# Mamba scan in an AdaLN kernel: decays as differences of running sums, read back per step from DRAM

## The chip, the cores and the metric

The kernel runs on one core of one Trainium2 chip. The metric is device time in microseconds (us), from three runs of the kernel before. TensorE (PE) does the matmuls into eight PSUM banks, ScalarE (ACT) activations and copies, VectorE (DVE) and GpSimd (POOL) elementwise work, SyncE (SP) issues the DMAs. The engines run their own queues in program order and wait for each other by semaphores.

## The reference

Two layers, each with a mixer and a mixture of experts; the change touches the mixer of layer 0 alone, a Mamba-2 scan over 4 sequences of 256 positions, 64 heads of 64 channels in 8 groups that share B and C (state size 128):

```
x, Bm, Cm = silu(causal_conv4(h @ [Wx, WB, WC]))
dt = softplus(h @ Wdt + dt_bias);  dA = exp(dt * A),  A = -exp(A_log)
state_t = dA_t * state_{t-1} + dt_t * x_t * B_t        # per head, 64 x 128
y_t     = state_t . C_t + D * x_t
out     = rmsnorm(y * silu(h @ Wz)) @ Wout
```

Written out, y_t is a sum over s <= t of (C_t . B_s) * exp(la_{s+1} + ... + la_t) * dt_s * x_s with la = dt * A. The kernel builds that matrix of decays block by block.

## The kernel before, in words

The program is a row of blocks with a barrier between them. The set-up block (L322 to L494) loads, normalises, transposes and computes `dt` and `la`. The Mamba block (L525 to L913) has 32 steps: `i // 4` is the group of 8 heads, `i % 4` the sequence. The order of every engine's work is written out by hand, step by step; the next step's projections are spread among this step's scan.

In a step a sequence's 256 positions are two chunks of 128. **TensorE**: five `project` calls for step i+1 (12 matmuls of 256 columns each, three for each product since operands are split in a high and a low part), `x_rows` (x transposed), the products C.B (L632, L633), `half_decay` and four `decays` (two 512-column matmuls each: a constant triangle times rows that POOL has made, which gives the sums of `la` between two positions), `out_proj` of step i-1, the off-diagonal block through a state at the chunk's edge (L649), the scan itself (L661) and `square_rows`. **ScalarE**: `tap`, `xtok` copies (L736), `exps` (exp from PSUM to `ebuf` in SBUF, L703), `squares`, `silu`, `gate`, and once for each group `split_hi` (L288), which splits the next group's weights. **VectorE**: `conv_rest` (six operations each, L842), `gm` (C.B under the causal mask, L896), `masked` (`ebuf` times `gm`, both in SBUF, L855), the off-block's two operations (L909, L872), `scan_out`, `out_sum`. **GpSimd**: `decay_rows` (the rows of `la`, 8 operations in a step, L770), `scaled`, `gated`, `square_sum`, and `split_lo` once for each group.

SP loads the next group's weights, `load_group(g)`, as soon as `split_lo(g - 1)` has freed the raw buffer, which happens at steps 1, 5, 9 and so on, some three steps before they are split at the end of step 4(g - 1):

```python
for g in range(1, GROUPS):
    sp.wait_ge(pool_wlo, NW * g)
    load_group(sp, g)
...
if i % B == 0 and i // B + 1 < GROUPS:
    split_hi(act, i // B + 1)
```

Of the kernel before, what the change touches and what calls it, by code (L numbers as in the profile page):

```python
# [49 lines left out]
ARENA = 23610  # L50
HALVES = 14340
# [6 lines left out]
def build(nc, A, out):  # L58
    with ExitStack() as ctx:
# [21 lines left out]
        tri_gt_r = sb("tri_gt_r", [P, P], F32R)  # L81
# [119 lines left out]
        def load_gate(eng, m):  # L201
# [19 lines left out]
        la = take(2, NT, HEADS)  # L221
        dte = take(B, HEADS)
        ef = take(2, B, HEADS)
# [4 lines left out]
        ebuf = take(2, 4, P)  # L228
        mbuf = take(2, 4, 4, P)
        xtok = take(2, GC)  # L230
        xd = take(2, GC)
        xe = take(GC)
        gm = take(2, 3 * P)
        gt = take(2, XT, S)
        ef_wide = take(GC)
# [3 lines left out]
        ef_t = mod[:, :, S:S + P]  # L239
        off = mod[:, :, S + P:S + 2 * P]  # L240
# [5 lines left out]
        rbuf = takeh(2, 4, 4, P)  # L246
# [15 lines left out]
        la_r = sb("la_r", [P, NT, HEADS], F32R)  # L262
        wdt_r = rbuf[:, 0, 0, :].rearrange("p s (k n) -> p s k n", k=KD)

        (ld_x, ld_const, ld_mod, ld_row, ld_conv, act_cs, dt_chain, act_exp, pe_dt, pe_ef, act_ef,
         dve_setup, pe_cols, act_cols, dve_alog, act_wdt, dve_wdt, ld_a, act_whi, pool_wlo, dve_dw) = (
            sem(n) for n in "ld_x ld_const ld_mod ld_row ld_conv act_cs dt_chain act_exp pe_dt pe_ef act_ef "
            "dve_setup pe_cols act_cols dve_alog act_wdt dve_wdt ld_a act_whi pool_wlo dve_dw".split())
# [53 lines left out]
        with nc.Block() as block:  # L322
            @block.sync
            def _(sp):
# [23 lines left out]
                sp.wait_ge(st_mod, 32)  # L348

            @block.scalar  # L350
            def _(act):
# [16 lines left out]
                act.wait_ge(pe_ef, 1)  # L368
                nc.scalar.activation(ef.rearrange("p a b h -> p (a b h)"), bank[4][:, :], ACT.Exp).then_inc(act_ef, 1)

            @block.gpsimd
            def _(pool):
                norm_pool(pool, 0)
                split_lo(pool, 0)

            @block.tensor
            def _(pe):
# [44 lines left out]
                pe.wait_ge(dve_setup, 1)  # L422
                for b in range(B):
                    nc.tensor.matmul(bank[4][:, b * HEADS:(b + 1) * HEADS], tri_gt, la[:, 0, 2 * b, :],
                                     start=True, stop=True)
                    last = nc.tensor.matmul(bank[4][:, (B + b) * HEADS:(B + b + 1) * HEADS], tri_le,
                                            la[:, 0, 2 * b + 1, :], start=True, stop=True)
                last.then_inc(pe_ef, 1)

            @block.vector  # L430
            def _(dve):
# [5 lines left out]
                nc.vector.tensor_copy(tri_gt_r[:, :], tri_gt)  # L437
# [33 lines left out]
                for odd in (11, 9, 7, 5, 3):  # L471
# [13 lines left out]
                nc.vector.tensor_tensor(la[:, 0], dt, bc(a_log.unsqueeze(1), [P, NT, HEADS]), ALU.mult).then_inc(dt_chain, 1)  # L485
                dve.wait_ge(dt_chain, n + 3)
                nc.vector.tensor_scalar(la[:, 0], la[:, 0], -1.0, -1.0e4, ALU.mult, ALU.max).then_inc(dve_setup, 1)
                dve.wait_ge(dve_setup, 1)
                nc.vector.tensor_copy(la_r[:, :, :], la[:, 0]).then_inc(dve_setup, 1)
                dve.wait_ge(dve_setup, 2)  # L490
                nc.vector.tensor_tensor(la[:, 1], la[:, 0], la_r[:, :, :].bitcast(F32), ALU.subtract).then_inc(dve_setup, 1)
                dve.wait_ge(act_ef, 1)
                nc.vector.tensor_tensor(dte, ef[:, 0], dt.rearrange("p (b c) n -> p b c n", c=2)[:, :, 0, :],
                                        ALU.mult).then_inc(dve_setup, 1)  # L494
# [3 lines left out]
                 "pool_xe pool_r pe_l act_e dve_m pe_y dve_y pe_off dve_off dve_g pool_g pe_ef act_ef act_efw act_sq pool_sq "  # L498
                 "pe_out dve_out pool_w").split()
        q = {n: sem("m_" + n) for n in names}  # L500
        (pe_conv, act_tap, dve_chain, dve_conv, act_xc, pe_gate, act_sg, pe_g, dve_gm, pe_xt, act_xt, pool_xd,
         pool_xe, pool_r, pe_l, act_e, dve_m, pe_y, dve_y, pe_off, dve_off, dve_g, pool_g, pe_eft, act_eft, act_efw, act_sq, pool_sq,
         pe_out, dve_out, pool_w) = (q[n] for n in names)
# [6 lines left out]
        FIRST_L = 3  # L510
# [14 lines left out]
        with nc.Block() as block:  # L525
            @block.sync
            def _(sp):
                for g in range(1, GROUPS):
                    sp.wait_ge(pool_wlo, NW * g)
                    load_group(sp, g)  # L530
                    if g >= 2:
                        sp.wait_ge(pe_out, B * (g - 1))
                        load_out(sp, g)

            @block.tensor
            def _(pe):
# [21 lines left out]
                def x_rows(i, c):  # L558

                    if i and c == 0:  # L560
                        pe.wait_ge(act_e, 4 * i)
                    if i and c == 1:
                        pe.wait_ge(dve_off, i)
# [5 lines left out]
                def half_decay(i):  # L569

                    pe.wait_ge(act_xt, 2 * i + 1)
                    pe.wait_ge(act_efw, i + 1)
                    for m in range(XT):
                        last = nc.tensor.transpose(W0[:, m * P:(m + 1) * P], ef_wide[:, m * P:(m + 1) * P], ident)
                    last.then_inc(pe_eft, 1)

                def decays(u):

                    i, k = u // 4, u % 4
                    pe.wait_ge(pool_r, u + 1)  # L580
                    if k == 0:
                        pe.wait_ge(act_xt, 2 * i + 2)
                    elif k == 1:
                        pe.wait_ge(act_eft, i + 1)
                    else:
                        pe.wait_ge(act_e, u - 1)
                    for s_ in range(2):
                        last = nc.tensor.matmul(work[(FIRST_L + k) % 2][:, :], tri_gt_r[:, :],  # L588
                                                rbuf[:, s_, u % 4].rearrange("p a b -> p (a b)"),
                                                start=s_ == 0, stop=s_ == 1)  # L590
                    last.then_inc(pe_l, 1)

                def out_proj(i):

                    g = i // B
                    if i:
                        pe.wait_ge(dve_out, 2 * i)
                    pe.wait_ge(pool_w, g + 1)
                    pe.wait_ge(pool_g, i + 1)
                    for c in range(2):  # L600
                        for m in range(XT):
                            nc.tensor.matmul(OB[:, c * D:(c + 1) * D], gt[:, i % 2, m, c * P:(c + 1) * P],  # L602
                                             w_out[:, g % 2, m, :], start=m == 0, stop=m == XT - 1)
# [12 lines left out]
                for i in range(STEPS):  # L616
# [7 lines left out]
                    if more:  # L624
                        project(i + 1, 1)

# [7 lines left out]
                    half_decay(i)  # L634
                    decays(4 * i)
# [1402 lines left out]
```

## Time and profile before

| | |
|---|---|
| device time, three runs | 1366.74 us median (1365.78 to 1367.95) |
| span of the profiled execution | 1365.8 us |
| busy: PE, DVE, ACT, POOL | 87%, 70%, 49%, 53% |
| first projection of the Mamba block to its last sum | 67.70 to 739.1 us |

The profiled execution's span stands at the lowest of the three runs, 0.9 us under the median, so that sums against it are 0.9 us low for the median. Busy shares are means over the whole program; inside the Mamba block POOL and PE are both near 90%. A busy PE counts the tail of each matmul, so the time from the start of one group of matmuls to the start of the next says what the group costs.

### The profile page before, as it was taken

How to read it: one execution, taken by the hardware profiler on the slowest of the kernel's cores; microseconds unless marked ns; L12 is line 12 of the kernel's file. 1: busy time of each engine (PE TensorE's matmuls, PEld its weight loads, DVE VectorE, ACT ScalarE, POOL GpSimd, SP SyncE). 2: the span in 40 equal slices, each digit the busy share in tenths (PEclk: the TensorE clock that was granted, in tenths of full speed). 3: DMA queues.
4: the chain of work that ended last, by engine and by line, in shares of the span. 5: the costliest groups of instructions: out<-in, count | busy, mean ns of one | idle time of the engine just before them, and what ended most of it. 6: DMA issues, size and time to landing. Idle time of an engine off the chain costs nothing. (4 is left out here: it accounts for less than half of the span.)

```text
span 1365.8 us, 21618 instructions
## 1 busy us (share of the span) xinstructions
PE 1187.4 (87%) x7721; PEld 1002.9 (73%) x7721; DVE 957.6 (70%) x2040; ACT 672.6 (49%) x1298; POOL 721.4 (53%) x603
## 2 busy tenths in 40 slices
PE   5379989999899999989994789999598999699997
PEld 1268878878787888878873567888487777488886
DVE  3868888888888888888885366553756666455555
ACT  2257676667667577667661323221354444431211
POOL 0368999899998999999885210000413233200001
PEclk9589999999999999999997799999687777799999
DMA  7011001010100101000003502200300000600000
GB/s 263 1 40 40 1 17 40 17 39 1 54 2 16 40 2 54 2 17 1 1 1 92 145 0 64 64 1 1 112 1 1 1 1 1 176 4 1 1 1 31
DMA packets 43409, 46.00 MB, mean 34 GB/s; under 512 B 2455, under 2 KB 36463, under 8 KB 43303
## 3 DMA queue, kind: packets, MB, share of 16 engines
q1 hardware_dynamic: 43303, 44.61, 11.0%
q8 instruction: 63, 1.03, 0.3%
q14 instruction: 43, 0.35, 0.1%
HBM read 43.51 MB, written 1.10 MB: 33 GB/s over the span
## 5 line engine op out<-in xcount | busy, mean ns | idle before, releaser
L187 PE MATMUL bank<-hT_hi,halves 128*128 128x256 f32 (+4 forms) x820 | 273.7, 334 | 25.4 <-DVEq L847 23.4
L188 PE MATMUL bank<-hT_lo,halves 128*128 128x256 f32 (+4 forms) x820 | 256.4, 313 | 0.0
L189 PE MATMUL bank<-hT_hi,halves 128*128 128x256 f32 (+4 forms) x820 | 255.0, 311 | 0.0
L842 DVE SCALAR_TENSOR_TENSOR arena<-bank,arena 128x255 f32<-128x255 f32 (+2 forms) x576 | 232.7, 473 | 13.6 <-ACT arena L680 12.3
L855 DVE TENSOR_TENSOR arena<-arena 128x512 f32<-128x512 f32 x128 | 189.9, 1524 | 45.9 <-ACT arena L703 41.2
L187 PEld LDWEIGHTS bank<-hT_hi,halves 128*128 128x128 f32 (+3 forms) x820 | 155.8, 190 | 53.4 <-DVEq L847 38.2
L188 PEld LDWEIGHTS bank<-hT_lo,halves 128*128 128x128 f32 (+3 forms) x820 | 155.9, 190 | 10.7 <-issue 1.7
L189 PEld LDWEIGHTS bank<-hT_hi,halves 128*128 128x128 f32 (+3 forms) x820 | 155.2, 189 | 11.4 <-issue 2.6
L770 POOL TENSOR_TENSOR halves<-const,la_r 128x512 fp32r<-128x512 f32 x128 | 153.9, 1203 | 11.7 <-POOLq L322 11.7
L770 POOL TENSOR_TENSOR halves<-const,arena 128x512 fp32r<-128x512 f32 x128 | 146.6, 1145 | 0.0
L680 ACT ACTIVATE arena<-bank,arena 128x256 f32<-128x256 f32 x192 | 94.9, 575 | 98.5 <-PE bank L189 98.5
L602 PE MATMUL bank<-arena 128*128 128x256 f32 x512 | 118.0, 384 | 5.8 <-POOL arena L797 5.7
L1561 POOL TENSOR_TENSOR arena<-arena 128x512 f32<-128x512 f32 x48 | 50.1, 1044 | 130.6 <-DVE arena L1674 129.4
L602 PEld LDWEIGHTS bank<-arena 128*128 128x128 f32 x512 | 98.4, 193 | 21.5 <-issue 6.6
L780 POOL TENSOR_TENSOR arena<-arena 128x512 f32<-128x512 f32 x96 | 107.2, 1147 | 11.5 <-ACT arena L736 11.5
L797 POOL TENSOR_TENSOR arena<-arena,h 128x1024 f32<-128x1024 f32 x32 | 76.1, 2378 | 45.9 <-DVE arena L872 45.9
L1870 POOL TENSOR_TENSOR y_acc<-y_acc,mod 128x256 f32<-128x256 f32 x8 | 6.1, 795 | 170.7 <-DVE y_acc L1945 170.7
L588 PE MATMUL bank<-halves,tri_gt_r 128*128 128x512 f32 x256 | 81.5, 419 | 10.8 <-ACT mod L740 8.4
L661 PE MATMUL bank<-arena 128*64 128x128 f32 x1024 | 68.0, 277 | 21.4 <-DVE arena L855 21.4
L1546 POOL TENSOR_TENSOR y_acc<-y_acc,mod 128x256 f32<-128x256 f32 x8 | 6.6, 857 | 150.3 <-POOLq L981 150.3
L1933 DVE TENSOR_TENSOR arena<-bank,arena 128x512 f32<-128x512 f32 x34 | 23.6, 693 | 80.6 <-ACT arena L1902 80.4
L661 PEld LDWEIGHTS bank<-arena 128*64 128x64 f32 x1024 | 54.8, 136 | 31.3 <-DVE arena L855 26.9
(257 smaller groups left out, 2556.8 us busy)
## 6 DMA issues: line engine op xcount, KB each, us to landing
arena<-in_L_attn_Wx SPq DMA_DIRECT2D x8, 512.0 KB, 3.5
arena<-in_L_attn_Wz SPq DMA_DIRECT2D x8, 512.0 KB, 4.9
arena<-in_L_attn_Wout SPq DMA_DIRECT2D x8, 512.0 KB, 3.8
mod<-mod_rows SPq DMA_DIRECT2D x4, 1024.0 KB, 5.4
arena<-in_L_wmod SPq DMA_DIRECT2D x2, 1536.0 KB, 10.4
arena<-in_L_ffn_w_gate SPq DMA_DIRECT2D x4, 704.0 KB
arena<-in_L_ffn_w_up SPq DMA_DIRECT2D x4, 704.0 KB
arena<-in_L_ffn_w_down SPq DMA_DIRECT2D x4, 704.0 KB
```

Of the source, the lines that this page charges most:

```text
L187: nc.tensor.matmul(out, left[0], right[0], start=first, stop=False)
L188: nc.tensor.matmul(out, left[0], right[1], start=False, stop=False)
L189: return nc.tensor.matmul(out, left[1], right[0], start=False, stop=last)
L588: last = nc.tensor.matmul(work[(FIRST_L + k) % 2][:, :], tri_gt_r[:, :], rbuf[:, s_, u % 4].rearrange("p a b -> p (a b)"), start=s_ == 0, ...
L602: nc.tensor.matmul(OB[:, c * D:(c + 1) * D], gt[:, i % 2, m, c * P:(c + 1) * P], w_out[:, g % 2, m, :], start=m == 0, stop=m == XT - 1)
L661: last = nc.tensor.matmul((Y0, Y1)[m // 2][r0:r0 + HD, m % 2 * S + c * P:m % 2 * S + (c + 1) * P], xd[:, c, hh * HD:(hh + 1) * HD], mbuf[: ...
L680: nc.scalar.activation(acc[:, p_, m % 2, :], pair_of(i, p_)[:, (m % 2) * S:(m % 2 + 1) * S], ACT.Identity, bias=conv_b[:, ct:ct + 1], scal ...
L770: last = nc.gpsimd.tensor_tensor(rbuf[:, s_, u % 4], bc(tri_le.unsqueeze(1), [P, 4, P]), bc(a.unsqueeze(2), [P, 4, P]), ALU.mult)
L780: return nc.gpsimd.tensor_tensor(dst.rearrange("p (h d) -> p h d", d=HD), xtok[:, c].rearrange("p (h d) -> p h d", d=HD), bc(a.unsqueeze(2 ...
L797: nc.gpsimd.tensor_tensor(gt[:, i % 2], gt[:, i % 2], sg[:, i % 2], ALU.mult).then_inc(pool_g, 1)
L842: nc.vector.scalar_tensor_tensor(out=acc[:, p_, m % 2, sh:], in0=pair_of(i, p_)[:, (m % 2) * S:(m % 2 + 1) * S - sh], scalar=conv_w[:, ct, ...
L855: nc.vector.tensor_tensor(mbuf[:, i % 2, u % 4], ebuf[:, u % 2], bc(gm[:, i % 2, 2 * c * P:(2 * c + 1) * P].unsqueeze(1), [P, 4, P]), ALU. ...
```

## The change

The decay between s and t becomes a difference of two running sums. They are made once in the set-up: twelve matmuls with the causal triangle and with ones, a high part `cum_a` by ScalarE, the rest `cum_b` by VectorE, four stores to a DRAM tensor `cum_rows`. Each step reads its rows back by five DMAs (`load_decay`): 4 rows of 8 heads into partitions 32 to 35 of `c_rows`, and four times 8 rows into `c_cols`. The other partitions hold constant patterns that POOL writes once in the set-up (selection of heads; the causal mask as -32768). A decay tile is then three matmuls (two for the last block of a half): 256 columns over 128 partitions with the mask, 256 columns over 36 partitions, 512 columns over 36 partitions.

There is no chunk state any more: a head's upper blocks are one tile of 256 columns, and the lower right block one of 128, so that a step has six `decays`, `exps` and `masked` instead of four. The off-block, `half_decay`, `widen`, `ef_t`, `xe` and POOL's `decay_rows` are gone. `exps` works in place in PSUM, and `masked` reads PSUM. `scan`, `out_proj` and `scan_out` are cut in two halves, and the halves and the projections are put in another order. POOL's work in a step becomes two `scaled`, `gated` and `square_sum`.

```diff
+        def load_decay(eng, i):
+            g, b, r = i // B, i % B, i % 2
+            src = cum_rows[:, g * HG:(g + 1) * HG, b * S:(b + 1) * S]
+            eng.dma_start(c_rows[32:CR, r].bitcast(F32), src).then_inc(ld_c[r], 16)
+            for n in range(4):
+                eng.dma_start(c_cols[n * HG:(n + 1) * HG, r, n // 2, :].bitcast(F32), src[n]).then_inc(ld_c[r], 16)
...
                 sp.wait_ge(st_mod, 32)
+                sp.wait_ge(pool_c, 10)
+                sp.wait_ge(act_cum, 2)
+                for s_ in range(2):
+                    sp.dma_start(cum_rows[2 * s_], cum_a[s_ * HEADS:(s_ + 1) * HEADS, :]).then_inc(st_cum, 16)
+                sp.wait_ge(dve_cum, 2)
+                for s_ in range(2):
+                    sp.dma_start(cum_rows[2 * s_ + 1], cum_b[s_ * HEADS:(s_ + 1) * HEADS, :]).then_inc(st_cum, 16)
+                sp.wait_ge(st_cum, 64)
+                load_decay(sp, 0)
+                load_decay(sp, 1)
...
+                def pattern(i, n):
+                    nc.gpsimd.tensor_scalar(c_rows[0:CM, i], bc(pick[:, 0:HG].unsqueeze(2), [CM, HG, S]), -1.0, None,
+                                            ALU.mult).then_inc(pool_c, 1)
...
-                for g in range(1, GROUPS):
-                    sp.wait_ge(pool_wlo, NW * g)
-                    load_group(sp, g)
-                    if g >= 2:
-                        sp.wait_ge(pe_out, B * (g - 1))
-                        load_out(sp, g)
+                for i in range(2, STEPS):
+                    g = i // B
+                    if i == 2 or (i % B == B - 1 and 0 < g < GROUPS - 1):
+                        sp.wait_ge(pool_wlo, NW * (g + 1))
+                        load_group(sp, g + 1)
+                    sp.wait_ge(pe_l, LU * (i - 1))
+                    load_decay(sp, i)
...
+                def decays(i, u):
+                    if u == 0:
+                        pe.wait_ge(ld_c[i % 2], LC * (i // 2 + 1))
+                    if u < 2:
+                        pe.wait_ge(act_xt, 2 * i + u + 1)
+                    else:
+                        pe.wait_ge(dve_m, LU * i + u - 1)
+                    hq, kb = u // 3, u % 3 // 2
...
+                    nc.tensor.matmul(to[:, :, 0:P], left[:, 0], heads[:, :, 0:P], start=True, stop=False)
+                    if kb == 0:
+                        nc.tensor.matmul(to[:, :, P:S], left[0:CR, 0], heads[0:CR, :, P:S], start=False, stop=False)
+                    nc.tensor.matmul(to, left[0:CR, 1], heads[0:CR], start=False, stop=True).then_inc(pe_l, 1)
...
+                                last = nc.tensor.matmul((Y0, Y1)[hq][r0:r0 + HD, mm * S + kb * P:(mm + 1) * S],
+                                                        xd[:, kb, hh * HD:(hh + 1) * HD], m_,
+                                                        start=kb == 0, stop=kb == 1)
...
+                def exps(i, u):
+                    act.wait_ge(pe_l, LU * i + u + 1)
+                    nc.scalar.activation(work[u % 2][:, :], work[u % 2][:, :], ACT.Exp).then_inc(act_e, 1)
...
-                for u in range(4):
-                    decay_rows(u)
...
+                    nc.vector.tensor_tensor(
+                        mbuf[:, slot, u % 3].rearrange("p (h t) -> p h t", h=n),
+                        work[u % 2][:, :].rearrange("p (h t) -> p h t", h=n),
+                        bc(gm[:, i % 2, g0:g0 + t].unsqueeze(1), [P, n, t]), ALU.mult).then_inc(dve_m, 1)
```

On SP the weights of group 2 stand in the Mamba block like this before: they follow those of group 1 and wait for POOL alone (`pool_wlo`).

```order
L278 DMA arena<-in_L0_attn_Wx 128x2x512 [waits pool_wlo]
L278 DMA arena<-in_L0_attn_WB 128x2x128
L278 DMA arena<-in_L0_attn_WC 128x2x128
L278 DMA arena<-in_L0_attn_Wz 128x2x512
L281 DMA arena<-in_L0_attn_Wout 128x4x256 [waits m_pe_out]
```

In the changed kernel the same load stands behind the decay rows of steps 5 and 6, the latter waiting for all decays of step 4 (`m_pe_l`, 30 of them):

```order
L295 DMA halves<-cum_rows 4x8x256 [waits m_pe_l]
L297 DMA halves<-cum_rows 8x256 x4
L295 DMA halves<-cum_rows 4x8x256 [waits m_pe_l]
L297 DMA halves<-cum_rows 8x256 x4
L285 DMA arena<-in_L0_attn_Wx 128x2x512 [waits pool_wlo]
L285 DMA arena<-in_L0_attn_WB 128x2x128
L285 DMA arena<-in_L0_attn_WC 128x2x128
L285 DMA arena<-in_L0_attn_Wz 128x2x512
L295 DMA halves<-cum_rows 4x8x256 [waits m_pe_l]
```

The group's load has thus moved from behind step 1's POOL work to behind step 4's last decay tile; the same holds for groups 3 to 7.

On TensorE a step of before begins with a projection and the x transposes (L565), and another projection stands between these and the first decay tile (of each projection's twelve matmuls one stands here):

```order
L189 MATMUL bank0<-hT_hi,halves 128x256
L565 MATMUL bank2<-const,arena 128x128 [waits m_act_e,m_act_xc]
L565 MATMUL bank2<-const,arena 128x128 x3
L565 MATMUL bank3<-const,arena 128x128 [waits m_dve_off]
L565 MATMUL bank3<-const,arena 128x128 x3
L187 MATMUL bank1<-hT_hi,halves 128x256 [waits m_act_sg]
```

In the changed kernel the C.B products and two decay tiles come straight after the transposes, and the projection behind them:

```order
L629 MATMUL bank3<-const,arena 128x128 x3
L706 MATMUL bank4<-arena 128x256 [waits m_dve_gm,m_act_xc]
L707 MATMUL bank4<-arena 128x128
L647 MATMUL bank2<-halves 128x2x128 [waits m_act_xt,ld_c_odd]
L649 MATMUL bank2<-halves 128x2x128
L650 MATMUL bank2<-halves 128x512
L647 MATMUL bank3<-halves 128x2x128 [waits m_act_xt]
L649 MATMUL bank3<-halves 128x2x128
L650 MATMUL bank3<-halves 128x512
L190 MATMUL bank1<-hT_hi,halves 128x256 [waits m_act_sg]
```

The projection that stood between the transposes and the first decay tile has moved behind the second tile, and each tile from the third on waits for VectorE's multiply two tiles earlier (`m_dve_m`).

## Rows read from the trace of the kernel before

**Rows 1.** Windows: busy us of each engine, granted clock, DMA share, GB/s; Mamba block.

```profile
77.00:750.00 673.00, 601.75 (x4575) 530.65 (x4574) 563.82 (x1007) 445.31 (x727) 605.22 (x484) 0.98 0.07 22
```

**Rows 2.** Waits of PE from 189 to 515 us: total us, times, longest.

```profile
PE bank L661 <- DVE arena L855: 12.4, 12, 1.4
```

**Rows 3.** Single lines of VectorE: count, ns minimum/median/maximum, first and last start.

```profile
L896 DVE TENSOR_TENSOR arena<-bank,const x32: 552/559/561, 89.1 to 716.5; 128x384 f32<-128x384 f32 x32
...
L855 DVE TENSOR_TENSOR arena<-arena x128: 692/1525/2937, 91.6 to 722.4; 128x512 f32<-128x512 f32 x128
...
L909 DVE TENSOR_TENSOR mod<-bank,mod x32: 676/678/691, 101.9 to 724.0; 128x512 f32<-128x512 f32 x32
```

**Rows 4.** Timeline of PE over one step: start us, us from first start to end.

```profile
559.78 1.13 PE L588 MATMUL bank<-halves,tri_gt_r 128*128 128x512 f32 x4
560.75 3.62 PE L602 MATMUL bank<-arena 128*128 128x256 f32 x16
564.44 0.38 PE L187 MATMUL bank<-hT_hi,halves 128*128 128x256 f32 x1
...
568.54 1.97 PE L661 MATMUL bank<-arena 128*64 128x128 f32 x32
570.43 0.61 PE L610 MATMUL bank<-const,mod 128*128 128x1 f32 x4
570.90 0.37 PE L187 MATMUL bank<-hT_hi,halves 128*128 128x256 f32 x1
...
572.42 1.03 PE L565 MATMUL bank<-const,arena 128*128 128x128 f32 x8
573.21 0.36 PE L187 MATMUL bank<-hT_hi,halves 128*128 128x256 f32 x1
...
574.72 0.59 PE L632 MATMUL bank<-arena 128*128 128x256 f32 x2
...
575.38 0.60 PE L574 MATMUL bank<-const,arena 128*128 128x128 f32 x4
```

**Rows 5.** Timeline of all engines where a step begins: transposes, taps, copies, conv_rest.

```profile
512.44 1.04 PE L565 MATMUL bank<-const,arena 128*128 128x128 f32 x8
512.64 1.02 ACT L680 ACTIVATE arena<-bank,arena 128x256 f32<-128x256 f32 x2 [1.82 <-PE bank L189]
...
513.56 1.07 ACT L736 COPY arena<-bank 128x512 f32<-128x512 f32 x2
...
514.07 2.42 DVE L842 SCALAR_TENSOR_TENSOR arena<-bank,arena 128x255 f32<-128x255 f32 x6
```

**Rows 6.** Page, part 5: busy us, mean ns of one, idle before.

```profile
L187 PEld LDWEIGHTS bank<-hT_hi,halves 128*128 128x128 f32 (+3 forms) x820 | 155.8, 190 | 53.4 <-DVEq L847 38.2
```

**Rows 7.** Timeline of SP: first and last DMA of one group's load.

```profile
126.01 0.37 SPq L278 DMA_DIRECT2D arena<-in_L_attn_Wx  x1
...
127.45 0.47 SPq L278 DMA_DIRECT2D arena<-in_L_attn_Wz  x1
```

**Rows 8.** Page, part 6: KB each, median us from issue to landing.

```profile
arena<-in_L_attn_Wz SPq DMA_DIRECT2D x8, 512.0 KB, 4.9
```

**Rows 9.** Timeline of ACT: the split of a group's weights.

```profile
589.24 2.60 ACT L288 CAST halves<-arena 128x1024 fp32r<-128x1024 f32 x4
```

**Rows 10.** Timeline of PE: the longest wait in the block's first step.

```profile
96.66 0.38 PE L187 MATMUL bank<-hT_hi,halves 128*128 128x256 f32 x1 [3.82 <-DVEq L847]
```

**Rows 11.** Windows, columns as in Rows 1, soon after that wait.

```profile
98.20:101.40 3.20, 3.20 (x17) 3.20 (x16) 3.16 (x5) 1.23 (x2) 3.20 (x3) 0.50 0.00 0
```

**Rows 12.** Timeline at the end of the set-up: PE's sums, then SP's first DMA.

```profile
62.61 0.69 PE L424 MATMUL bank<-arena,const 128*128 128x64 f32 x2 [16.65 <-DVE arena L487]
...
65.66 0.63 PE L426 MATMUL bank<-arena,const 128*128 128x64 f32 x2
...
67.67 0.37 SPq L278 DMA_DIRECT2D arena<-in_L_attn_Wx  x1
```

**Rows 13.** Waits of SP: total us, times, longest.

```profile
SPq L198 <- DMA mod_rows<-arena: 1.8, 1, 1.8
```

More of the change, by code:

```diff
@@ L421, in _ @@
                 last.then_inc(pe_dt, 1)
-                pe.wait_ge(dve_setup, 1)
+                pe.wait_ge(dve_setup, 3)
                 for b in range(B):
[L424 to L428, printed above, removed]
+                    cum = dt_bank[b // 2][:, b % 2 * S:(b % 2 + 1) * S]
+                    early_, late_ = (lac[:, 2 * b + c].rearrange("p s h -> p (s h)") for c in range(2))
+                    nc.tensor.matmul(cum[:, 0:P], early_, tri_le, start=True, stop=True)
+                    nc.tensor.matmul(cum[:, P:S], late_, tri_le, start=True, stop=False)
+                    last = nc.tensor.matmul(cum[:, P:S], early_, ones, start=False, stop=True)
+                    if b % 2:
+                        last.then_inc(pe_cum, 1)
             @block.vector
@@ L509, in build @@
         work = (W0, W1)
-        FIRST_L = 3
+        LU = 6
         def conv_tile(g, m):
@@ L593, in out_proj @@
[L593 to L603, printed above, removed]
+                def decays(i, u):
[6 more added lines that the diff above has]
+                    hq, kb = u // 3, u % 3 // 2
+                    n, t = (4, P) if kb else (2, S)
+                    h0 = 4 * hq + 2 * (u % 3) * (1 - kb)
+                    to = work[u % 2][:, :].rearrange("p (h t) -> p h t", h=n)
+                    heads = c_rows[:, i % 2, h0:h0 + n, kb * P:S]
+                    left = c_cols[:, i % 2, :, kb * P:(kb + 1) * P]
+                    nc.tensor.matmul(to[:, :, 0:P], left[:, 0], heads[:, :, 0:P], start=True, stop=False)
+                    if kb == 0:
+                        nc.tensor.matmul(to[:, :, P:S], left[0:CR, 0], heads[0:CR, :, P:S], start=False, stop=False)
+                    nc.tensor.matmul(to, left[0:CR, 1], heads[0:CR], start=False, stop=True).then_inc(pe_l, 1)
@@ new lines, in out_proj @@
+                def out_proj(i, c):
+                    g = i // B
+                    if c == 0:
+                        if i:
+                            pe.wait_ge(dve_out, 2 * i)
+                        pe.wait_ge(pool_w, g + 1)
+                        pe.wait_ge(pool_g, i + 1)
+                    for m in range(XT):
+                        nc.tensor.matmul(OB[:, c * D:(c + 1) * D], gt[:, i % 2, m, c * P:(c + 1) * P],
+                                         w_out[:, g % 2, m, :], start=m == 0, stop=m == XT - 1)
@@ L640, in _ @@
-                    decays(4 * i + 3)
                     if i:
-                        out_proj(i - 1)
+                        out_proj(i - 1, 0)
+                    decays(i, 4)
                     if more:
                         project(i + 1, 3)
-                    pe.wait_ge(pool_xe, i + 1)
-                    pe.wait_ge(act_e, 4 * i + 3)
-                    pe.wait_ge(dve_gm, i + 1)
-                    for m in range(XT):
-                        last = nc.tensor.matmul(W1[:, m * P:(m + 1) * P], xe[:, m * P:(m + 1) * P],
-                                                gm[:, i % 2, P:2 * P], start=True, stop=True)
```

293 lines of the change are left out of this document (135 added, 158 removed).

## The prediction

> **What bounds the kernel now.** I read the windows first: in the Mamba block PE is busy for 602 of 673 us and POOL for 605, at a granted clock of 0.98, and the DMA share is 0.07 [rows 1]. The step comes next: `gm` starts 32 times from 89.1 to 716.5 us, so a step lasts 627.4 / 31 = 20.24 us on average [rows 3]. The list of waits tells what TensorE waits for: in sixteen steps the scan waited 12 times, 12.4 us in all, for VectorE's `masked` [rows 2]. That operation takes 1525 ns in the median and 692 at least, while one of the same 512 elements with one input in PSUM takes 676 to 691 [rows 3]. Last, the timeline of PE prices each group of matmuls by the distance between starts [rows 4]: project 1.52 us (570.90 to 572.42), transposes 0.79, C.B 0.66, four decay matmuls of 512 columns 0.97, out_proj 3.69, scan 1.89, square_rows 0.47. So the step is TensorE's own work plus some two us of waits, most of them for VectorE; POOL, though full, mostly runs beside.
>
> **The change, step by step: TensorE.** Decay columns: a tile has 1024, a step 6 x 1024 = 6144, that is 12 x 512 at 0.97 / 4 = 0.243 us: 2.9 us. The scan has 384 columns for each head instead of 256: 1.89 x 1.5 = 2.8. With five projections (7.6), transposes, C.B, out_proj and square_rows as before, a step holds 7.6 + 0.8 + 0.7 + 2.9 + 3.7 + 2.8 + 0.5 = 19.0 us of TensorE work. What leaves (off-block, half_decay, old tiles) is nearly paid back.
>
> A 36-row matmul has no row here. I price it by its columns like a 128-row one; the lower bound is nothing (the 8 x 512 columns that are 36 rows high run beside others, 1.9 us less), the upper an exposed weight load of 0.19 us [rows 6] for each of a step's 16 matmuls, 3.0 us more. I take the middle, since project's matmuls come each 1.52 / 12 = 0.13 us although each has such a load. The Trainium skill (TensorE: Matmul & The Clock Gate, Part 3, The mechanism) says that weight loads overlap matmuls in flight only when their row groups differ. By it the step would be 3.0 us longer; the rows of project contradict it, since its matmuls share all rows.
>
> **The waits that stay.** Let the step begin at 0 with project. It ends at 1.5, transposes at 2.3, C.B at 3.0. From rows 5, counted from the transposes' start at 512.44: taps run from +0.20 to +1.22, the two `xtok` copies end at +1.65 and +2.19. So the first tile starts at 1.52 + 1.65 + 0.1 = 3.3 (0.3 waited), the second at 3.8 (0.05), project follows to 5.8. VectorE's conv_rest runs from 2.8 to 5.2 (2.42 us [rows 5]), `gm` (0.56 [rows 3]) to 5.9, the first multiply, 0.68 now that one input is in PSUM, to 6.5. The third tile waits for it until 6.6 (0.8) and the fourth for the second multiply until 7.3 (0.2). Behind that the queues don't meet: the multiplies of tiles 3 and 4 end near 11, after the second conv_rest, when TensorE is still in the first half of out_proj; the last ends near 16, before the scan's second half at 19. The `exps` need the exp table, but it loads while VectorE is in conv_rest. Waits: 1.35 us. **The step: 19.0 + 1.3 = 20.3 us, against 20.24: 31 x 0.06 = +2 us.** Bounds 19.7 and 21.0 (what a few 0.1 us at the joints give): -17 to +24.
>
> The Trainium skill (SBUF — State Buffer, "Who interferes with whom") says that a VectorE operation with two SBUF inputs contends with a GpSimd operation that reads SBUF, and one with a single SBUF input doesn't. L855 against L909 agrees [rows 3]. The multiplies thus fall from 4 x 1.5 to 6 x 0.68 us a step, but VectorE leaves the place where it was waited for and stands, with conv_rest and `gm`, at another one.
>
> **At no cost.** ScalarE gets two more exps (0.54 each, as an `xtok` copy [rows 5]) and loses the copies of `ef_t` and `widen`; its cover is the 1.82 us that it waits for TensorE at each step's end [rows 5]. `load_decay` of step i is issued when step i-2's tiles are done, a whole step of 20 us before its tiles; a load of four big DMAs landed 4.9 us after issue [rows 8]; if that cover failed the first tile would wait, as below. POOL loses eight operations a step, and nothing waited long for it.
>
> **A load that comes late.** SP issues group g+1's weights (g from 1 to 6) behind `load_decay(4g+2)`, which waits for all tiles of step 4g; ScalarE's `split_hi(g+1)` wants them at the end of that same step. Before, POOL freed the buffer three steps earlier and nothing waited. Counted from the last tile of step 4g: the five small DMAs take 5 x 0.48 us (127.45 - 126.01 over three [rows 7]) = 2.4; the first of the four big ones then goes, the last follows 1.44 later and lands after 4.9 [rows 8]: 8.7 so far, with 0.1 for the semaphore 8.8; the split takes 2.6 [rows 9]: 11.4. Only then can ScalarE take the next taps, which in the steady step are due after half an out_proj, a project, half a scan, square_rows, the next project and 0.2: 1.85 + 1.52 + 1.42 + 0.47 + 1.52 + 0.2 = 7.0, less the last tile's tail of some 0.25: 6.75. All of ScalarE's queue stands behind the split, so do the `xtok` copies, and TensorE waits for these at the first tile, VectorE for the taps. **Each such step loses 11.4 - 6.75 = 4.65 us**, six of them. After an idle of 3.82 us before [rows 10] the granted clock was soon 0.50, 1.2 GHz, for 3.2 us [rows 11]: 1.6 us of work lost. Here the wait of the third and fourth tile takes up 1.0 of it: 0.6. **6 x 5.25 = +31 us.** Bounds: 2.5 (landing 1 us sooner, the split overlapping) and 6.7 each: 15 to 40. Group 1's load is issued when the block begins and stays free.
>
> **The set-up.** From the first sum on PE to the block's first DMA it took 67.67 - 62.61 = 5.06 us [rows 12]. After: three VectorE operations of 512 elements at up to 0.69, 2.1; twelve matmuls at (65.66 - 62.61) / 7 = 0.44 with a tail, 5.4; copy 0.54 and subtraction 0.68 with joints, 1.5; two stores and the wait for them, by the wait of 1.8 for such a store [rows 13], 2.4; ten DMA issues at 0.48, 4.8, since the barrier stands behind them; the barrier, taken as 0.3. Together 16.5: **+11.4**. POOL's patterns run beside VectorE's `dt` chain and delay it like L855, by two or three operations at 0.8: +2, bounds 0 and 7. They end before the sums do, else they cost more, within that bound. **+13.4**, bounds 10 to 19. At the end of the block one VectorE addition like L909 leaves the chain, with little else: -1.
>
> **Sum:** 1365.8 + 13.4 + 2 + 31 - 1 = 1411; the median of the runs stands 0.9 above that execution: **1412 us**, slower by 3.3%.
>
> **Rivals.** (A) The load comes in time: it lands with ScalarE still busy, or splitting isn't in the way. For it: these are 1.25 MB that before crossed without notice. Against: the order of the waits leaves no freedom. 1366.7 + 13.4 + 2 - 1 = 1381.
> (B) Faster: the 36-row matmuls run beside others. For it: the scan's halves do, 32 passes of 128 columns in 1.89 us where the transposes' 8 take 0.79 [rows 4]. Against: tiles write one bank, one after the other. At its limit 1.9 us a step: 1412 - 31 x 1.9 = 1353. It decides from (13.4 + 31 + 2 - 1) / 31 = 1.5 us a step.
> (C) Weight loads lie open: 16 a step at 0.19, 1412 + 31 x 3.0 = 1505; those of the 36-row matmuls alone (10 a step) 1412 + 31 x 1.9 = 1471. Against: project's distance of 0.13 us. The rule of the Trainium skill quoted above would do this here.
> (D) The change doesn't do what it says on VectorE: multiplies from PSUM stay at 1.5. Then tiles 3 and 4 wait 0.8 longer each: 1412 + 31 x 1.6 = 1462. Against: L909 never above 691.
>
> **Chances.** Forecast 0.72 (1390 to 1435), A 0.13, B 0.06, C 0.03, D 0.06. Range 1378 to 1440: it takes in A and leaves out B, C, D and some of the forecast's own edge. What a measurement can tell from no change is 0.2%, 2.7 us. Slower holds the forecast, C, D and nearly all of A: 0.89; of A some and a weak B are no change, 0.03; the rest of B and of A faster: 0.08.
>
> **What would show it.** Right: `gm` starts 20.3 us apart in quiet steps; the steps that begin groups 1 to 6 are followed by one some 5 us longer, in which ScalarE's cast waits for the DMA of `in_L_attn_Wz` and PE for `xtok`; the block's first DMA is near 81 us instead of 67.67; the multiplies take 0.68. Wrong: quiet steps under 19 us (then TensorE's columns are cheaper than priced), casts that wait for nothing, or tiles of three matmuls that take more than 0.6 us without a wait.

## The result, and the profile after

The changed kernel takes 1469.48 us (median of four runs, 1466.14 to 1477.43) against 1367.35 us of the kernel before on the same chip: a ratio of 1.0748, 95% interval 1.0714 to 1.0783. The forecast was 1412 us, range 1378 to 1440. It had the sign, not the size: some 57 us are missing from the sum.

First the windows of the Mamba block, as in [rows 1] (PE, PEld, VectorE, ScalarE, POOL, then granted clock).

```profile
100.00:835.00 735.00, 695.62 (x4424) 546.19 (x4424) 447.65 (x978) 445.74 (x725) 256.47 (x193) 0.96 0.06 19
```

VectorE and POOL have become light, as the change intends. PE is busy for 95% of a longer block. The lines that answer to [rows 3], `gm` (L914) and the multiplies (L877), with count, ns minimum/median/maximum, first and last start:

```profile
L914 DVE TENSOR_TENSOR arena<-bank,const x32: 554/556/558, 111.8 to 815.6; 128x384 f32<-128x384 f32 x32
...
L877 DVE TENSOR_TENSOR arena<-bank,arena x192: 681/693/697, 112.4 to 830.1; 128x512 f32<-128x512 f32 x192
```

The multiplies cost the 0.68 us forecast, instead of 1.5. But `gm` starts 32 times within 703.8 us, against 627.4 before: 76 of the 104 us that the span grew are in the steps, 22.7 are in front of the first `gm` (89.13 to 111.81), 5 behind the last. The timeline of VectorE gives the length of a quiet step, `gm` to `gm`:

```profile
339.92 0.56 DVE L914 TENSOR_TENSOR arena<-bank,const 128x384 f32<-128x384 f32 x1
361.30 0.56 DVE L914 TENSOR_TENSOR arena<-bank,const 128x384 f32<-128x384 f32 x1
382.68 0.56 DVE L914 TENSOR_TENSOR arena<-bank,const 128x384 f32<-128x384 f32 x1
```

21.38 us, not 20.3. The timeline of PE shows where in that step, at the fifth tile and the project behind it (L647 is the 128-row matmul of a tile, L649 and L650 the 36-row ones, L190 the first of a project's three):

```profile
367.38 0.47 PE L647 MATMUL bank<-halves 128*128 128x256 f32 x1
367.77 0.38 PE L649 MATMUL bank<-halves 36*128 36x256 f32 x1
368.00 0.39 PE L650 MATMUL bank<-halves 36*128 36x512 f32 x1
368.32 0.39 PE L190 MATMUL bank<-hT_hi,halves 128*128 128x256 f32 x1
```

A tile of 1024 columns takes 0.94 here, 0.83 to 0.86 at the step's other three, where 0.49 was priced, and waits for nothing. The timeline of the weight loads in the same stretch:

```profile
367.35 0.19 PEld L647 LDWEIGHTS bank<-halves 128*128 128x128 f32 x1
367.77 0.18 PEld L649 LDWEIGHTS bank<-halves 36*128 36x128 f32 x1 [0.23 <-issue]
367.88 0.19 PEld L650 LDWEIGHTS bank<-halves 36*128 36x128 f32 x1
368.32 0.19 PEld L190 LDWEIGHTS bank<-hT_hi,halves 128*128 128x128 f32 x1 [0.25 <-issue]
368.43 0.19 PEld L191 LDWEIGHTS bank<-hT_lo,halves 128*128 128x128 f32 x1
```

The load of L650 begins 0.12 us ahead of its matmul, the load of L191 0.11 ahead of its own (368.54). The loads of L649 and L190, the two at which the height changes, begin with their matmul, after 0.23 and 0.25 us in which the loader stood still for no reason that the profile names.

The late load came where it was forecast. The timelines of ScalarE at the end of step 8 (its cast L303 splits the weights of group 3) and of PE behind it (its first tile waits for the `xtok` copy, L784), and the windows of the place:

```profile
310.00 2.60 ACT L303 CAST halves<-arena 128x1024 fp32r<-128x1024 f32 x4 [4.00 <-DMA arena<-in_L_attn_Wz]
...
314.14 0.55 PE L647 MATMUL bank<-halves 128*128 128x256 f32 x1 [4.38 <-ACT arena L784]
```

```profile
312.00:314.00 2.00, 0.00 (x0) 0.00 (x0) 0.45 (x2) 2.00 (x5) 0.00 (x0) 0.89 0.00 0
314.00:316.00 2.00, 1.86 (x4) 1.07 (x4) 1.98 (x6) 1.97 (x3) 1.93 (x2) 0.50 0.00 0
316.00:318.00 2.00, 2.00 (x7) 1.50 (x7) 1.53 (x3) 0.96 (x2) 0.10 (x1) 0.50 0.00 0
318.00:320.00 2.00, 2.00 (x11) 1.84 (x9) 0.41 (x1) 0.03 (x1) 0.00 (x0) 0.50 0.00 0
320.00:322.00 2.00, 2.00 (x8) 1.10 (x8) 0.98 (x3) 1.78 (x4) 0.00 (x0) 0.91 0.00 0
```

PE stands for 4.4 us and then runs at 0.50, 1.2 GHz, until past 320. In each of the six groups two steps together are longer than two quiet ones, by 6.4 to 6.7 us and once, where PE stood for 6.0, by 10.6: 43.3 us in all.

In the set-up the rows of VectorE and POOL show what the patterns (L406) do to VectorE's chain (the four lines of VectorE, then POOL):

```profile
43.56 3.89 DVE L328 TENSOR_SCALAR arena<-arena 4x512 f32<-4x512 f32 x1
...
61.20 8.47 DVE L533 SCALAR_TENSOR_TENSOR arena<-arena 128x512 f32<-128x512 f32 x5
...
71.89 0.43 DVE L547 TENSOR_SCALAR arena<-arena 128x512 f32<-128x512 f32 x1
72.35 0.43 DVE L549 TENSOR_SCALAR arena<-arena 128x512 f32<-128x512 f32 x1
```

```profile
41.81 5.36 POOL L406 TENSOR_SCALAR halves<-arena 64x2048 fp32r<-64x2048 f32 x1
```

L328 took 0.42 us before and L533 3.60. The operation that finishes `la` (L547) starts at 71.89 instead of 62.13 us. From L549 to the block's first DMA, at 89.17, it is 16.8 us.

### The profile page after: what moved, and what is told of

Its sections match the earlier page's. It is cut to its first block and busy times, and to the rows that moved or that the text cites. A ratio compares the mean times of both kernels' runs of the same rounds, so it can differ in the third digit from the quotient of the medians.

```text
span 1470.1 us, 20955 instructions
## 1 busy us (share of the span) xinstructions
PE 1287.3 (88%) x7601; PEld 1024.5 (70%) x7601; DVE 865.4 (59%) x2044; ACT 676.0 (46%) x1299; POOL 393.6 (27%) x325
## 5 line engine op out<-in xcount | busy, mean ns | idle before, releaser
L190 PE MATMUL bank<-hT_hi,halves 128*128 128x256 f32 (+4 forms) x820 | 281.0, 343 | 16.9 <-PEq L337 10.3
L191 PE MATMUL bank<-hT_lo,halves 128*128 128x256 f32 (+4 forms) x820 | 256.5, 313 | 0.0
L190 PEld LDWEIGHTS bank<-hT_hi,halves 128*128 128x128 f32 (+3 forms) x820 | 158.6, 193 | 52.8 <-issue 36.5
L763 ACT ACTIVATE bank<-bank 128x512 f32<-128x512 f32 x192 | 109.8, 584 | 135.6 <-PE bank L650 134.6
L192 PEld LDWEIGHTS bank<-hT_hi,halves 128*128 128x128 f32 (+3 forms) x820 | 159.3, 194 | 10.6 <-issue 1.0
L191 PEld LDWEIGHTS bank<-hT_lo,halves 128*128 128x128 f32 (+3 forms) x820 | 159.5, 194 | 9.9 <-issue 1.0
L877 DVE TENSOR_TENSOR arena<-bank,arena 128x512 f32<-128x512 f32 x192 | 127.6, 690 | 37.2 <-ACT bank L763 28.9
L679 PE MATMUL bank<-arena 128*128 128x256 f32 x512 | 128.6, 396 | 4.1 <-POOL arena L826 4.1
L647 PE MATMUL bank<-halves 128*128 128x256 f32 (+1 forms) x192 | 86.8, 452 | 34.7 <-ACT arena L784 32.6
L831 POOL TENSOR_TENSOR mod<-mod 128x512 f32<-128x512 f32 x32 | 40.7, 1273 | 267.9 <-ACT mod L769 267.9
L665 PE MATMUL bank<-arena 128*64 128x256 f32 (+1 forms) x1024 | 98.7, 335 | 0.0
L650 PE MATMUL bank<-halves 36*128 36x512 f32 x192 | 86.2, 449 | 0.0
L1577 POOL TENSOR_TENSOR arena<-arena 128x512 f32<-128x512 f32 x48 | 50.1, 1043 | 134.6 <-DVE arena L1690 133.5
L647 PEld LDWEIGHTS bank<-halves 128*128 128x128 f32 x192 | 38.5, 200 | 66.0 <-issue 55.2
L665 PEld LDWEIGHTS bank<-arena 128*64 128x64 f32 x1024 | 63.9, 137 | 27.9 <-issue 1.5
L817 POOL TENSOR_TENSOR arena<-arena 128x512 f32<-128x512 f32 x64 | 65.1, 1036 | 64.6 <-ACT arena L784 64.6
```

What stands on the lines that cost most here:

```text
L190: nc.tensor.matmul(out, left[0], right[0], start=first, stop=False)
L191: nc.tensor.matmul(out, left[0], right[1], start=False, stop=False)
L192: return nc.tensor.matmul(out, left[1], right[0], start=False, stop=last)
L647: nc.tensor.matmul(to[:, :, 0:P], left[:, 0], heads[:, :, 0:P], start=True, stop=False)
L650: nc.tensor.matmul(to, left[0:CR, 1], heads[0:CR], start=False, stop=True).then_inc(pe_l, 1)
L665: last = nc.tensor.matmul((Y0, Y1)[hq][r0:r0 + HD, mm * S + kb * P:(mm + 1) * S], xd[:, kb, hh * HD:(hh + 1) * HD], m_, start=kb == 0, sto ...
```

## The experiments

Each is the changed kernel with one edit, unless said otherwise. Theory H: a weight load lies open wherever the height of the matmuls changes. Its rivals are R1 (36-row matmuls are slow in themselves) and R2 (strided columns, or the round over ScalarE and VectorE, set the tile).

**Full height.**

```diff
-  nc.tensor.matmul(to[:, :, P:S], left[0:CR, 0], heads[0:CR, :, P:S], ...)
+  nc.tensor.matmul(to[:, :, P:S], left[:, 0], heads[:, :, P:S], ...)
-  nc.tensor.matmul(to, left[0:CR, 1], heads[0:CR], ...)
+  nc.tensor.matmul(to, left[:, 1], heads, ...)
```

> Every decay matmul takes all 128 rows (rows 64 to 127 of the second left copy are zeros). The matmul on the second half of the columns then also adds the mask where the kernel has none: the decays of late times against early ones come out wrong, the instructions are the same in number and size. Theory H: a weight load is left open, 0.19 us, wherever the height of the matmuls changes between 128 and 36 rows, 12 times a step. Then a tile takes 0.49 us instead of 0.87, the waits of the third and fourth tile come back (1.0 us), and the quiet step is 20.1 us (19.6 to 20.6) instead of 21.38: 1469 - 31 x 1.3 = 1429 us, 1415 to 1440. Rival R1: a 36-row matmul is slow in itself, whatever stands beside it: the same result here, told apart by the run with another order. Rival R2: the columns read in two pieces of 128, or the round over ScalarE and VectorE, set the tile: step 21.4 and 1469 us as before.

1409.33 us (ratio 1.0308, 1.0283 to 1.0334), 60 less, where some 40 were expected: quiet steps are 19.9 us, 1.48 less (46 over 31 steps), and the six late loads now cost 33.8 us over quiet steps instead of 43.3. The timeline of PE, two tiles (L650, L652, L653) and the project behind them:

```profile
255.38 0.35 PE L650 MATMUL bank<-halves 128*128 128x256 f32 x1 [0.15 <-ACT arena L787]
255.58 0.28 PE L652 MATMUL bank<-halves 128*128 128x256 f32 x1
255.69 0.39 PE L653 MATMUL bank<-halves 128*128 128x512 f32 x1
255.93 0.27 PE L650 MATMUL bank<-halves 128*128 128x256 f32 x1
256.04 0.28 PE L652 MATMUL bank<-halves 128*128 128x256 f32 x1
256.15 0.40 PE L653 MATMUL bank<-halves 128*128 128x512 f32 x1
256.39 0.28 PE L190 MATMUL bank<-hT_hi,halves 128*128 128x256 f32 x1
...
258.60 0.49 PE L650 MATMUL bank<-halves 128*128 128x512 f32 x1 [0.69 <-DVE arena L880]
```

More rows cost nothing: two tiles take 1.01 us, 0.46 for the second, and the wait of the third tile for VectorE, foretold at 0.8 and swallowed by the open loads, is back with 0.69. R2 falls: the columns and the round over the other engines are the same.

**Another order.** Tiles 1 and 3 issue their 36-row matmuls first, so that two tiles share one stretch of 36 rows; no matmul changes.

```diff
+  rev = u in (1, 3)
+  if rev: nc.tensor.matmul(to, left[0:CR, 1], heads[0:CR], start=True, ...)   # 36 rows
+  else:   nc.tensor.matmul(to[:, :, 0:P], left[:, 0], heads[:, :, 0:P], start=True, ...)
...
```

> The tiles 1 and 3 of a step issue their 36-row matmuls first and the 128-row one last, so that the height changes 8 times a step instead of 12; all matmuls stay as they are. Theory H (an open weight load of 0.19 us at each change of height): 4 x 0.19 = 0.76 us less a step, some of it taken back as waits of the tiles 3 and 4: quiet step 20.6 to 21.0, 1446 to 1458 us. Rival R1 (36-row matmuls are slow in themselves) and rival R2 (strided columns or the round over the other engines): step 21.4, 1469 us.

1452.76 us (1.0623, 1.055 to 1.0696); quiet steps 21.0 us. The weight loads of tiles 2 and 3 (L657 and L649 of 36 rows, then L653, then L655 of 128):

```profile
250.12 0.18 PEld L657 LDWEIGHTS bank<-halves 36*128 36x128 f32 x1 [0.24 <-issue]
250.29 0.18 PEld L649 LDWEIGHTS bank<-halves 36*128 36x128 f32 x1
250.47 0.18 PEld L653 LDWEIGHTS bank<-halves 36*128 36x128 f32 x1
250.90 0.19 PEld L655 LDWEIGHTS bank<-halves 128*128 128x128 f32 x1 [0.25 <-issue]
```

Loads from 36 to 36 rows run ahead (the matmuls of L649 and L653 start at 250.46 and 250.70), those at either end start with their matmul (250.12 and 250.90). From L649, 36 rows and 512 columns, to its 36-row neighbour it is 0.24 us, as long as at full height (256.15 to 256.39 above). So the same 36-row matmuls cost no more than 128-row ones where their neighbour has 36 rows, and R1 falls. Of the 0.76 us the step gains 0.38; a wait of 0.27 for VectorE at the third tile takes most of the rest.

**What counts as a change.** The 36-row matmuls get 100 rows, then 64.

```diff
-  left[0:CR, 0], heads[0:CR, :, P:S]  ...  left[0:CR, 1], heads[0:CR]
+  left[0:n, 0],  heads[0:n, :, P:S]   ...  left[0:n, 1],  heads[0:n]      # n = 100, n = 64
```

> The 36-row matmuls take 100 rows (the added rows of the second copy are zeros; the mask of rows 64 to 99 is added where the kernel has none, so some decays come out wrong). Asks what counts as a change in theory H. If it is the height itself, 100 against 128 rows leaves the weight load open as 36 does: quiet step 21.4 us, tiles of 0.87. If it is which quarters of 32 rows the matmul takes, 100 rows take all four as 128 do: quiet step 19.9 us, tiles of 0.57, as at full height.

> The 36-row matmuls take 64 rows (the added rows are zeros, the result is the same). Both readings of theory H, the height or the quarters of rows taken, leave the load open: quiet step 21.4 us. Rival: what costs is a height that is no multiple of 32 rows: quiet step 19.9 us.

100 rows: 1409.29 us (1.0302, 1.0273 to 1.033), step 19.9. 64 rows: 1465.75 us (1.0714, 1.0684 to 1.0744), step 21.4. The timeline of PE, a tile of three matmuls with 100 rows:

```profile
254.86 0.28 PE L650 MATMUL bank<-halves 128*128 128x256 f32 x1
254.99 0.29 PE L652 MATMUL bank<-halves 100*128 100x256 f32 x1
255.11 0.40 PE L653 MATMUL bank<-halves 100*128 100x512 f32 x1
```

and with 64 rows:

```profile
361.32 0.38 PE L650 MATMUL bank<-halves 128*128 128x256 f32 x1
361.64 0.38 PE L652 MATMUL bank<-halves 64*128 64x256 f32 x1
361.86 0.39 PE L653 MATMUL bank<-halves 64*128 64x512 f32 x1
```

From the 128-row matmul to the next it is 0.13 us with 100 rows and 0.32 with 64. So it is not a change of height as such. The runs fit the reading by quarters of 32 rows that a matmul takes: with all four, as 128 rows do, the load is hidden; with two it lies open. No height that takes three quarters (65 to 96 rows) was run, so whether three would do, or whether the border is simply at 64 rows, is not shown.

**The load in time.** The weights of a group are issued three steps earlier.

```diff
-  if i == 2 or (i % B == B - 1 and 0 < g < GROUPS - 1):
+  if i == 2 or (i % B == 0 and 0 < g < GROUPS - 1):
       sp.wait_ge(pool_wlo, NW * (g + 1))
       load_group(sp, g + 1)
```

> The sync engine issues the weights of group g+1 three steps earlier (before load_decay(4g) instead of load_decay(4g+3)), when GpSimd has just freed the buffer. Theory L: the two long steps in each of the six groups, together 6.75 us over two quiet steps, come from the late landing, so all of it goes but what group 0 shows with its load in time (1.3 us): 6 x 5.5 to 6 x 6.75, 1429 to 1437 us, ScalarE's cast waits for no DMA and the granted clock stays at full between 300 and 330 us. Rival: the splitting itself (2.6 us of casts, then the subtractions on GpSimd) makes the steps long: less than 15 us gained.

1427.04 us (1.0432, 1.0404 to 1.046), 42 less, where 32 to 40 were expected. The steps that lost 6.6 us are at 21.5 and 21.38, `gm` takes 664.1 us from first to last start instead of 703.8, and the windows of the place show PE busy at full clock:

```profile
312.00:316.00 4.00, 4.00 (x25) 3.27 (x23) 3.89 (x10) 2.45 (x4) 0.00 (x0) 1.00 0.00 0
316.00:320.00 4.00, 4.00 (x28) 2.79 (x27) 2.41 (x5) 1.61 (x3) 3.73 (x3) 1.00 0.04 10
```

The rival falls: the split itself costs 0.1 us a group.

**Both together:** full height and the early load.

> Full height (with its misplaced mask, as before) and the early load together, the set-up as the change has it. If the two causes add up: 30 steps of 19.9 us and a last one of 16.6 against the 664 us of the early load alone are 50 us less than its 1427: 1377 us, 1372 to 1382, still above the kernel before by the set-up's 19 us less what the shorter steps give. Rival: part of the 60 us that full height gained were shorter stalls, which the early load removes anyway, or a new wait appears: 1385 us or more.

1378.48 us (1.0081, 1.0053 to 1.0109), as expected if the causes add up. The first and last start of `gm` with the early load alone, with the early load and one more edit (the loads behind the barrier, below) that leaves the steps as they are, and with full height and the early load:

```profile
L914 DVE TENSOR_TENSOR arena<-bank,const x32: 554/556/559, 110.8 to 774.9; 128x384 f32<-128x384 f32 x32
...
L914 DVE TENSOR_TENSOR arena<-bank,const x32: 554/556/559, 105.5 to 765.4; 128x384 f32<-128x384 f32 x32
...
L917 DVE TENSOR_TENSOR arena<-bank,const x32: 554/555/559, 111.5 to 727.6; 128x384 f32<-128x384 f32 x32
```

`gm` takes 616.0 us here, 11.4 less than before the change, 48.0 less than with the early load alone (664.1) and 43.9 less than in the run between (659.9). The runs of the first two lines differ in the second step, 25.6 us with a stretch of half clock in the one and 21.4 in the other. So the open loads cost 43.9 us in steps at full clock, 1.48 in each quiet one; the other 4 of the 48.0 are that stretch. The gains in time, 60 us for full height and 42 for the early load, don't add up to the 91 of both: full height alone had already shortened the six stalls that the early load removes.

**The set-up's patterns,** on top of the early load.

```diff
+  nc.vector.tensor_scalar(npick, pick[:, 0:HG], -1.0, None, ALU.mult)
...
-  nc.gpsimd.tensor_scalar(c_rows[0:CM, i], bc(pick[:, 0:HG].unsqueeze(2), [CM, HG, S]), -1.0, None, ALU.mult)
+  nc.gpsimd.tensor_copy(c_rows[0:CM, i], bc(npick.unsqueeze(2), [CM, HG, S]))
```

> With the early load of the run before it (1427 us) as base: VectorE negates the pick once, and GpSimd's two patterns of 64 x 2048 become copies like the other two (1.96 us) instead of tensor_scalar operations (5.4 us). Theory P: VectorE's operations beside a pattern are held up for as long as the pattern runs (3.89 us for one of 0.42, 8.47 for five of together 3.60), so the set-up is shorter by nearly 2 x 3.4 us: first DMA of the Mamba block 5 to 7 us sooner, 1420 to 1422 us. Rival: the patterns stand beside the set-up's path, which waits for other engines there: under 1.5 us, 1426 to 1427.

1424.07 us (1.042, 1.0392 to 1.0449). The timeline of VectorE, the operations that were 3.89 and 8.47 us:

```profile
43.53 0.42 DVE L329 TENSOR_SCALAR arena<-arena 4x512 f32<-4x512 f32 x1
43.98 2.00 DVE L331 TENSOR_SCALAR arena<-arena 4x512 f32<-4x512 f32 x1
...
57.70 6.73 DVE L535 SCALAR_TENSOR_TENSOR arena<-arena 128x512 f32<-128x512 f32 x5
```

The block's first DMA is at 84.07 us, against 89.51 with the early load alone: 5.4 sooner. The times, 1419 to 1432 us against 1424 to 1428, overlap and don't show it. L331 and L535 still stand behind the copies that remain, which is the rest of the 9.8.

**The loads behind the barrier,** first with the late load, then on top of the early one.

```diff
-  sp.wait_ge(st_cum, 64); load_decay(sp, 0); load_decay(sp, 1)      # end of the set-up
+  sp.wait_ge(st_cum, 64); load_decay(sp, 0); load_decay(sp, 1)      # start of the Mamba block
```

> The wait for the stores of the running sums and the ten DMA issues of load_decay(0) and load_decay(1) move behind the barrier, to the start of the sync engine's part of the Mamba block. Theory S: the barrier stood behind them; TensorE's first matmul of the block is at 80.7 instead of 89.2 us and its five projects and the transposes (10 us) cover the load: 1469 - 8.5 = 1461 us, 1459 to 1463. Rival: the load then comes too late for the first tile, which waits as long as before the barrier: 1467 to 1470 us.

> The early load (1427 us) with the loads of the first two steps behind the barrier, since the spread of the run with the late load hid the size. Theory S, corrected by its trace (first matmul of the block at 83.28 instead of 89.21 us, since the issue of the four stores stays ahead of the barrier): 5.5 to 6 us less, 1421 us. Rival: what starts earlier waits as long at the first steps: no change, 1427 us.

1468.32 us, but from 1460 to 1476 (1.0755, 1.0693 to 1.0818), and 1425.50 us (1.0419, 1.0398 to 1.0441): both inconclusive as times. In the traces the block's first matmul is at 83.28 instead of 89.21 us and at 84.17 instead of 89.55 (I had forgotten that the four stores' issue stays in front), and the first `gm` 5.4 sooner in either. What probably blurs the times is a stretch of half clock in the first steps, which some traces have: the second step lasted 25.6 us in the early load's profile and 21.4 in that of the second run here.

**One pass.** Both left copies hold all 32 column rows and four ones, copy 0 with the mask: a tile is 512 columns instead of 1024, all at 128 rows. First with the late load; then with all edits; then with all but the two in the set-up.

```diff
-  nc.tensor.matmul(to[:, :, 0:P], left[:, 0], heads[:, :, 0:P], start=True, stop=False)
-  if kb == 0: nc.tensor.matmul(to[:, :, P:S], left[0:CR, 0], heads[0:CR, :, P:S], start=False, stop=False)
-  nc.tensor.matmul(to, left[0:CR, 1], heads[0:CR], start=False, stop=True)
+  nc.tensor.matmul(to[:, :, 0:P], left[:, 0], heads[:, :, 0:P], start=True, stop=True)
+  if kb == 0: nc.tensor.matmul(to[:, :, P:S], left[:, 1], heads[:, :, P:S], start=True, stop=True)
...
```

> Both left copies hold all 32 column rows and four ones, copy 0 with the mask, copy 1 without: a tile is one pass of 512 columns at 128 rows instead of two passes, 1024 columns and three heights. The load stays late. Theory H (heights and columns): a tile takes 0.25 to 0.35 us; the third tile then waits 1.1 us for VectorE and the fourth 0.3, so that the quiet step is 19.0 us (18.6 to 19.4), against 19.9 with two passes at full height. Nine small DMAs a step instead of five make the late load later by 4 x 0.48 us: six times 7 us stay lost, and the first issues of the set-up take 2.6 us more: 1390 us, 1380 to 1400. Rival R2 (the round over ScalarE and VectorE sets the step): 19.9 us as at full height, 1415 to 1425.

> One pass, early load, cheap patterns and the loads behind the barrier together. If each cause stands for itself: 30 quiet steps of 19.0 us and a last one of 16 against the 664 us of the early load alone give 75 us less than its 1427, and 11 less in the set-up: 1341 us, 1330 to 1355, under the kernel before. Rival: they hide one another (a shorter step brings back the waits for ScalarE or the load, the set-up waits elsewhere): 1360 us or more.

> One pass and the early load, with the set-up as the change has it: all of the fastest version but its two edits in the set-up, whose worth the runs on the early load left inside their spread. If the 5.4 us that each took off the first step's start in the trace are time: 1347 + 11 = 1358 us, plus 1 for eight more DMA issues ahead of the barrier: 1356 to 1361. Rival: what starts earlier is lost again behind it (1 to 3 us of the 11 seen in the medians so far): 1348 to 1351.

1399.80 us (1.0223, 1.0206 to 1.024), 1346.68 us (0.9844, 0.982 to 0.9869) and 1360.06 us (0.9935, 0.9913 to 0.9958). Quiet steps are 19.2 us: half the columns gain only 0.7 on full height, since the third tile now waits 0.9 for VectorE. With all edits the kernel beats the one before by 1.6%; the medians of the last two versions lie 13 us apart (on two chips, on which the kernel before took 1369.18 and 1367.15), so what the two set-up edits take off the start is time (first `gm` at 100.97 instead of 115.77 us). The waits of PE from 200 to 515 us in the fastest version, beside [rows 2]:

```profile
PE bank L653 <- DVE arena L883: 14.8, 16, 1.0
PE bank L653 <- ACT arena L790: 3.9, 16, 0.5
```

## Why the prediction was wrong, step by step

The spans are 1365.8 and 1470.1 us, 104.3 apart; the sum had 45.4. (A run's device time stands some 2 us above its own span, 1472.1 and 1470.1 here, so the 0.9 that was added for the median should have been about 2.) From the traces:

| term | forecast | measured | from |
|---|---|---|---|
| 31 steps but for the open loads | +2 | -11.4 | 616.0 - 627.4 |
| open weight loads | 0 | +43.9 | 659.9 - 616.0 |
| the late load | +31 | +43.9 | 703.8 - 659.9, 1.3 of it a stretch of half clock in the second step |
| start to first `gm` | +13.4 | +22.7 | 111.81 - 89.13 |
| behind the last `gm` | -1 | +5.2 | 654.5 - 649.3 |

**The step that failed** is "A 36-row matmul has no row here. I price it by its columns like a 128-row one", with the middle taken "since project's matmuls come each 1.52 / 12 = 0.13 us although each has such a load". The price by columns is right: the run in another order has 0.24 us from a 36-row matmul of 512 columns to its 36-row neighbour. The fault is in the neighbour: project's row is one of matmuls that all take the same rows, and it says nothing of a load between matmuls that don't. Such a change occurs 12 times a step, 12 x 0.19 = 2.3 us, less the 0.69 of waiting for VectorE that it swallows: 1.6, and 1.48 measured in a quiet step. Rival C in its smaller form (1471) was this effect, though its count was ten loads of 36-row matmuls, not twelve changes; it got 0.03 because I put that row against it. That it lies 2 us from the measured median is luck: it adds 59 us where the runs show 43.9, and the rest of the sum was 15 too low. The Trainium skill (TensorE: Matmul & The Clock Gate, Part 3, The mechanism) has a weight load pulled ahead when its row group doesn't conflict with the matmuls in flight or when it goes to the background weight buffer, and says further on that it overlaps only when the row groups differ. These runs don't bear out the "only": the load is hidden between equal quarters of rows, 0.13 us from start to start, and open between two and four quarters, which differ but overlap, 0.32. So neither that rule nor my row priced this kernel.

**The work and the waits of a step** were right apart from that: with full height 19.9 us, of which the third tile waits 0.69 and the first 0.15, so work is 19.06 against 19.0 forecast, and waits are 0.84 instead of 1.35. Over 31 steps that is the -11.4 in the table, inside the bound of -17.

**"A load that comes late"** was right in place, cause and count: ScalarE's cast waits for the DMA of `in_L_attn_Wz` six times, and PE then for `xtok`. The size was 5.25 us a group and measured 6.4 to 6.7 five times and 10.6 once. PE's wait, 4.0 to 4.4 in the five, is near the 4.65; what was too small is "0.6" for the clock. I took 3.2 us at half clock from [rows 11], while here it lasts from 314 to past 320 us. And the wait of the third and fourth tile, which was to take up 1.0 of it, isn't there: in the two quiet steps from 339.9 us on PE waits for VectorE not once. At full height, where that wait is back, the six groups lose 4.9 to 6.1. Rival A is refuted by those waits, rival D by the 693 ns, rival B by the step.

**The set-up's chain** was right in sum, 16.8 us against 16.5, and partly by luck: from the issue of the last two stores at 80.78 us to that of the first load at 85.34 it is 4.6 us, where 2.4 were put, and from there to the block's first DMA 3.8, where 5.1 were put. **POOL's patterns** were priced at "+2, bounds 0 and 7" and cost 9.8 (L547 at 71.89 instead of 62.13). I priced each delay like L855, one operation that runs some 0.8 longer, for two or three of them. L533, whose operations have two SBUF inputs, lost 4.9 us. The other half shows another thing: L328, one SBUF input, normally 0.42 us, ends just after the pattern does (47.45 and 47.17). The Trainium skill (SBUF — State Buffer, "Who interferes with whom") lists `tensor_scalar` and copies among the operations that can take the port pair that VectorE and GpSimd share; whoever issues first keeps it for the whole instruction and the other blocks. The trace agrees on L328. The prediction gave the section's sentence on a single SBUF input without its condition, "outside the 2-port perf modes". Nor did I look at how long a pattern is: 5.4 us, 2.7 times its copy. The remaining 1.2 of the 22.7 us lie between the block's first DMA and the first `gm`; no run says why.

**Behind the last `gm`** 5.2 us more were measured, -1 forecast. Nothing there explains it: over the twelve runs this stretch takes from 648 to 655 us. It stays open.

## What to carry to other kernels

Before a weight load is counted as hidden, look whether the matmul ahead of it takes the same quarters of rows; rows added until all four were taken cost no time here and gave back 1.5 us of a 21.4 us step. When a load's issue is moved behind a new wait on the same queue, count from that wait to its user, and add the half clock that follows the stall. An engine that is idle anyway can still hold up another: price a GpSimd operation beside a VectorE chain by anything up to its whole length (here four patterns of together 14.7 us cost 9.8).

## What was unexpected in the hardware

Behind a 128-row matmul of 256 columns one of 100 rows starts after 0.13 us, one of 64 or 36 rows after 0.3 us, though it has fewer rows of weights to load. A wait of PE of 1.8 us in the second step of the early-load run was followed by a granted clock of 0.50 from 132 to 140 us and a step of 25.6 us; in others of these runs the same step took 21.4.
